# Unread matmuls on TensorE in two stretches where it stands idle: an adaLN block with attention and routed experts, on one core

## The edit

It adds two runs of matmuls whose results nobody reads. `stay_awake(bank[0], 22)` stands behind the turn of the first table, in the last batch alone: 22 matmuls of 128x256 (44 instructions). 72 matmuls of 128x128 (144 instructions) stand behind the last block's down matmul and ahead of the sums. Both write PSUM banks that later work starts over. None waits for a semaphore or raises one.

```diff
+            def stay_awake(to, times):
+                for _ in range(times):
+                    mm(to[:, 0:D], ident[:], sdn_s[:, 0, :], start=True, stop=True)
...
                 if not more:
                     pe.wait_ge(table_ready, 1)
                     turn_table(bank[6], range(1))
+                    stay_awake(bank[0], 22)
...
             run_blocks(pe, [turn_rows, turn_hidden, up, down], [0, 3, 1, 4], HEAD, experts_of_turn,
                        later=lambda: pe.wait_ge(table_loaded, 2))
+
+            for _ in range(72):
+                mm(bank[4][:, 0:P], ident[:], ident[:], start=True, stop=True)
```

## What the kernel has to compute

```python
h = _layernorm(x) * (1 + ca) + sa
x = x + ga * attn(h, W)                      # softmax(h K^T + causal) V, + h
h = _layernorm(x) * (1 + cb) + sb
x = x + gb * ffn(h, ...)
# ffn: sigmoid gate logits -> 4 of 8 groups -> 6 of 32 experts per row -> combine (T x E)
def expert_step(acc, inp):
    gu, dn, c = inp
    g = xf @ gu[:I].T
    u = xf @ gu[I:].T
    o = jax.nn.silu(g) * u @ dn.T
    return (acc + c[:, None] * o, None)
routed, _ = jax.lax.scan(expert_step, jnp.zeros_like(xf), (experts_gate_up, experts_down, combine.T))
sh = jax.nn.silu(xf @ shared_gate_w.T) * (xf @ shared_up_w.T)
return (routed + sh @ shared_down_w.T).reshape(b, s, h)
```

## The kernel as it stood

| what | value |
|---|---|
| median of 3 runs | 737.09 us (735.15 to 740.35) |
| profiled execution: its own time | 737.66 us |
| profiled execution: span | 735.9 us |
| TensorE busy | 674.3 us, 92% of the span |
| TensorE idle before the first transpose of L802 | 5.58 us |
| TensorE idle before the first matmul of L904 | 11.68 us |
| granted TensorE clock, 294 to 296 us, then 296 to 298, 298 to 308, 308 to 310, 310 to 312 | 1.00, then 0.53, 0.50, 0.56, 1.00 |
| granted TensorE clock, 710 to 712 us, then 712 to 714, 720 to 726, 726 to 728, 728 to 736 | 1.00, then 0.63, 0.50, 0.95, 1.00 |
| load of 2,432 KB of dn_s, issued at 293.98 us | lands after 12.5 us |

### Its profile

How to read it: one execution, slowest core, us unless ns; L and a number is a source line. 1 busy time by engine, 2 the same in 40 slices (tenths; PEclk the granted TensorE clock), 3 DMA queues, 4 the chain that set the end, 5 groups by cost and what they waited for, 6 DMA issues and landing times.

```text
span 735.9 us, 18618 instructions
## 1 busy us (share of the span) xinstructions
PE 674.3 (92%) x3390; PEld 525.8 (71%) x3391; DVE 415.8 (56%) x1489; ACT 377.2 (51%) x1179; POOL 422.0 (57%) x437
## 2 busy tenths in 40 slices
PE   5999999999999998699999999999998999989964
PEld 3665766566656665478778888888887877878844
DVE  5358686868686888655622222333345655646573
ACT  2454444444434342255566666666665656646630
POOL 1000757575757575766767777656656656646660
PEclk9999999999999999699999999999999999999987
DMA  5896223232323232956677777565588798777846
GB/s 175 282 352 218 111 94 119 86 120 85 118 85 120 92 121 93 344 167 200 208 237 253 233 240 224 165 188 176 172 301 299 261 311 287 272 233 254 280 177 229
DMA packets 85199, 146.82 MB, mean 200 GB/s; under 512 B 13827, under 2 KB 67485, under 8 KB 84896
## 3 DMA queue, kind: packets, MB, share of 16 engines
q1 hardware_dynamic: 60576, 87.02, 37.3%
q0 software_dynamic: 19968, 55.09, 20.2%
q10 hardware_dynamic: 4608, 4.20, 1.7%
HBM read 81.85 MB, written 68.59 MB: 204 GB/s over the span
## 4 chain that ended last, share of the span: by engine, by line
PE 44%; DVE 21%; DMA 11%; issue 9%; ACT 3%; SPq 2%; DVEq 1%; POOL 1%; POOLq 1%; ACTq 0%
PE bank L860 16%; PE bank L893 7%; DMA hT<-sorted_dram 6%; PE bank L849 4%; PE bank L688 4%; DMA y_dram<-h,place 4%; PE bank L652 3%; PE bank L872 2%; PE bank L812 2%; DVE dn_s L1374 2%; ACT dn_s L919 2%; DVE dn_s L1377 1%; DVE th L1248 1%; PE bank L904 1%; DVE st L1101 1%
## 5 line engine op out<-in xcount | busy, mean ns | idle before, releaser
L591 POOL DMA_INDIRECT y_dram<-h,place x224 | 229.2, 1023 | 133.1 <-issue 69.0
L562 POOL DMA_INDIRECT sorted_dram<-late,pos x192 | 189.5, 987 | 160.5 <-issue 124.5
L860 PE MATMUL bank<-gu_s,V 128*128 x896 | 234.4, 384 | 0.7 <-ACT V L1044 0.7
L860 PEld LDWEIGHTS bank<-gu_s,V 128*128 128x128 f32 x896 | 153.3, 191 | 14.9 <-issue 1.5
L893 PE MATMUL bank<-dn_s,h2T 128*128 x448 | 133.9, 381 | 0.2 <-ACT h2T L1056 0.2
L1064 ACT COPY h<-bank 128x256 f32<-128x256 f32 x224 | 83.6, 373 | 76.1 <-PE bank L893 58.4
L1050 ACT ACTIVATE h2T<-bank 128x128 f32<-128x128 f32 x224 | 62.9, 281 | 61.9 <-PE bank L860 61.3
L893 PEld LDWEIGHTS bank<-dn_s,h2T 128*128 128x128 f32 x448 | 85.2, 191 | 12.3 <-issue 0.8
L1044 ACT COPY V<-bank 128x256 f32<-128x256 f32 x224 | 84.7, 379 | 10.9 <-PE bank L849 10.9
L1056 ACT COPY h2T<-bank 128x128 f32<-128x128 f32 x224 | 63.8, 285 | 1.0 <-PE bank L872 0.5
L872 PE MATMUL bank<-ident,h2T 128*128 128x128 f32 x224 | 62.1, 277 | 2.3 <-DVE h2T L1474 2.3
(11 more groups left out here) (187 smaller groups left out, 958.6 us busy)
## 6 DMA issues: line engine op xcount, KB each, us to landing
hT<-sorted_dram SPq DMA_DIRECT2D x84, 152.0 KB
KT<-sorted_dram SPq DMA_DIRECT2D x84, 152.0 KB
late<-y_dram SPq DMA_DIRECT2D x14, 768.0 KB
gu_s<-guT SPq DMA_DIRECT2D x2, 4096.0 KB, 28.1
shared<-y_dram SPq DMA_DIRECT2D x7, 768.0 KB
ga_all<-y_dram SPq DMA_DIRECT2D x7, 768.0 KB
sorted_dram<-pad SPq DMA_DIRECT2D x33, 152.0 KB
V<-sorted_dram SPq DMA_DIRECT2D x28, 152.0 KB
```

The lines of the kernel that those rows point to most:

```text
L562: g.indirect_dma_start(out=sorted_dram[:, :], out_offset=bass.IndirectOffsetOnAxis(ap=pos[p][:, t, j:j + 1].bitcast(U32), axis=0), in_=row ...
L591: g.indirect_dma_start(out=y_dram[:, :], out_offset=bass.IndirectOffsetOnAxis(ap=dest[n][:, 0:1].bitcast(U32), axis=0), in_=yb[n], in_offs ...
L860: last = mm(bank[2 + n % 2][:, 0:2 * I], xgT[n % 2][:, P * k:P * (k + 1)], gu_s[:, k, bass.ds(e, 1), :].rearrange("p a n -> p (a n)"), sta ...
```

## Expected

TensorE was taken to be on the path that sets the end in both stretches, its work behind each wait stretched by half clock. Terms -0.9 + 1.4 = +0.5 us gave 737.6 us, range 735.3 to 740.0.

## Measured

About level: a run takes 0.44% more time than it did.

The changed kernel takes 741.81 us (median of 22 runs, 737.42 to 748.08), the kernel before 739.01 us in the 22 runs beside it (733.21 to 746.88). The ratio is 1.0044 with a 95% interval of 1.0023 to 1.0065: slower by 3.3 us (1.7 to 4.8), where 0.5 us was forecast.

A forecast was written before the change was run, and what follows sets the result against it.

The forecast's parts named there:

- a gain of 0.9 us in the first gap: First gap: 9.5 us of filler delays the transposes, but full-clock logits make the shared expert take 6.9 us instead of 7.95.
- a loss of 1.4 us in the second: Second gap: 15.4 us of filler starts the sums at 725.8; at full clock they end at 732.7, 1.4 us later.
- 0.107 was taken from the logits: Second filler: the logits' 16 instructions in 1.87 us give 0.107 us each, assumed for 128 columns too; 144 take 15.4 us.
- 6.9 us was taken: Sums behind the second gap: all at full clock, 32 x 0.215 = 6.9 us, a gain of at most 2.3.
- The strongest way to a larger loss: Short fillers: unhidden weight loads at 0.191 us each make the 144 take 27.5 us, end about 749 us; over 1% slower 0.03.
- The down weights' later load: First gap: the 0.9 us gain holds if these loads, issued 2.5 us later, hide behind the load still running.

## Looking back

### Why the prediction was wrong

The forecast was a gain of 0.9 us in the first gap (TensorE's wait for the normalised rows of the last batch, counted up to the first block's up matmul) and a loss of 1.4 us in the second (its wait for the first output rows, counted up to VectorE's last read of a sum): a loss of 0.5 us in sum. Measured: a loss of 3.3 us (1.7 to 4.8). The mechanism of the loss was named rightly: fillers too long for what the clock gives back. Both terms were mis-sized, and the larger error is in the first.

**Main cause, the 72 unread matmuls behind the last block: 2.2 us, in every profile that has them.** They keep TensorE at unread work for 16.24 us, 4.4 us past the moment when the first rows of the output are there, and the full clock shortens the sums by 2.0 us (7.07 instead of 9.11). From the last down matmuls to the last sum read, the three profiles of the changed kernel and the one with this filler alone took 24.23 to 24.24 us; the three with nothing there took 21.97 to 22.23. With 50 matmuls instead of 72 it took 21.23 us: it is the length that costs, not the filler as such. The forecast of 1.4 us had the right sign; of the 0.8 us that it lacked, 0.7 are the price of one filler instruction, 0.1117 us (144 of them in the 16.08 us from the filler's start to that of the sums) where 0.107 was taken from the logits, and 0.2 the sums, 7.07 us where 6.9 was taken.

**The step that failed: "Gain: 0.9 us" in the first gap.** It is 0.0 us at best. Two things were wrong in it.

- It took for granted that the clock stays full behind the filler. In the profiled execution of the changed kernel it fell to half in the logits, and the first block's up matmul came 26.3 us after the table's transposes instead of 23.7: 2.7 us lost. That was one in four profiles with the same 22 matmuls there; in the other three the clock held. So this loss comes in some executions and not in others of the same code. If one in four were its true share (an estimate on thin ground), it would be worth 0.7 us on average; with the 2.2 us of the second gap that is 2.9 us, inside the measured interval.
- It followed TensorE alone. The two profiles of the changed kernel that held the clock show TensorE at the first block's transposes 0.6 us earlier than before (21.75 us after the table's, not 22.39), near the 0.9 forecast, and the up matmul 0.1 us later than before. The filler had made the logits end 1.1 us later, and the forecast's own times had 0.9 of this. The kernel with this filler alone shows the same, 21.74 and 23.65 us. VectorE chooses the experts from the logits and only then serves the shared expert; ScalarE's second tanh waits for that, and its copies of the first block's rows wait behind the tanh. The critical path went over to VectorE, for which the granted TensorE clock made no difference where one of its instructions was seen at both: in the kernel before, an addition of 128x256 (L1598) took 0.42 us at 0.50 (at 722.22 us) and 0.42 us at 1.00 (at 728.61 us). That the path went over is read from the waits in the traces; no run shortened VectorE's part to try it.

**What was right.** The strongest way to a larger loss, weight loads that aren't hidden in the short fillers, did not occur: 144 instructions took 16.24 us and not 27.5. The down weights' later load was hidden: issued at 303.59 us instead of 301.37, it landed after 5.3 us instead of 7.3, and the first down matmul came only at 323.96 us.

**The range.** It ended at 740.0 us and the median was 741.81. Part of this is the reference: the first three runs of the kernel before gave 737.09 us, all 22 gave 739.01, and 35 further ones 737.68. Added to 737.09 us, the 2.8 us between the two medians end at 739.9, just inside the range, and the 3.3 us of the ratio at 740.4, just outside. The loss is several times the forecast either way.

**What stays open.** The intervals of the timed experiments, 0.3 to 0.4% to either side, are wider than the 2 us in question; the split rests on the stretches of the profiles, not on those times. The block loop took 391.3 to 395.2 us in eight profiles, and its length follows the time that TensorE spent in it at half clock: 391.3 to 392.4 us with about 3 us of it, 392.3 to 394.8 with 7, 395.2 with 10. Of 35 runs of the kernel before, those over 742 us had a mean granted clock of 0.971 to 0.976, those under 735 us one of 0.980 to 0.984. So much of the scatter that hides the 2 us goes with the granted clock, and in the profiles with its drops inside the loop. Which comes first there, a longer wait or the lower clock, is not shown. Of the four profiles that held the clock behind the first filler one had 3 us, one 7 and two 10; whether that filler has a part in the drops is open. So is whether the later start of the loads of the first blocks' rows has one.

### What to carry to other kernels

Here unread matmuls were worth at most what the slow clock cost the work behind the gap that sets the end (2.0 us of the sums in the second gap), and they stood in that work's way (until 4.4 us after its first rows were there): size them by when the awaited data lands, not by the whole gap, and count the work behind at the pace of its loads (1.9 to 2.3 us apart here), not at that of the clock. Follow each result that the filler delays to every engine that needs it; here TensorE reached the first block's transposes 0.6 us early and its up matmul 0.1 us late, behind ScalarE. The filler did not secure the clock for the thin work behind its own end (short instructions with a wait of 1.51 us between them): there it still fell in one of four profiles with 22 matmuls, and in the one with 13.

### What the runs showed of the hardware

- The same instructions, with the same 1.51 us wait, lost the clock in one of four profiles and kept it in three. The one fall, to 0.50, came 3.0 us after the filler ended. What decides in which execution it falls, no run shows.
- A matmul of 128 columns costs more than half of one with 256 when the clock is full: 0.1117 us for one instruction of the first (144 in 16.08 us, from the start of the first to that of the work behind them), 0.2159 us for the second (44 in 9.50 us, counted likewise). Both fillers ran at a granted clock of 1.00.
- The block loop was 3.2 us longer in the two profiles with 10 us at half clock than in the three with 3 us (means of 395.2 and 391.9 us): about half of the additional time at half clock.
- A sum over eight instructions of 256 columns takes 1.99 us at full clock, and the rows that feed it came 1.9 to 2.3 us apart. That is why the full clock gave back 2.0 us when TensorE started late and only 0.8 us when it started in time.
